# New order of all engines in a convolution, pooling, attention and experts kernel on one core

## The edit

- Every engine gets its order written out: an opening, a body for turns 2 to 5 that Python unrolls, and a closing part for groups 5 to 7 and the rest. There is no hardware loop. Conv0's tiles are placed singly among other products, and waits are written between them.
- rstd is split into a high and a low fp32r half (GpSimd, or VectorE for conv0), turned into rows by one product with the identity, copied by ScalarE (128 positions, 8 or 64 rows), and spread by one fp32r product with a selector for each block, in place of one fp32 product.
- PSUM: two banks for conv1 to conv3 (pA), one for the norms 1 and 2 (pV), two for conv0 (pZ, one of them shared with conv0's inputs), two for MLP and pooling (pM), one for attention and experts (pT). The first seven conv0 tiles of the kernel go to seven different banks.
- The experts' bias is stacked, high and low half in one product in place of two.
- SyncE no longer waits after each store for its end, and loads a group's experts as soon as the group before it is through its second layer.
- Products whose results nobody reads (idle_products, 128 x 512 fp32r) are put between the others from the last convolutions on.

```diff
+PICK = LOWBIAS + 1
+PICK0 = PICK + 4
+ZERO = PICK0 + 4 * PH
+NCONST = ZERO + 1
...
-        pF, pC = ps("pF"), [ps(f"pC{n}") for n in range(3)]
-        pM = [ps("pM0"), ps("pM1")]
-        pT = [ps("pT0"), ps("pT1")]
-        var_bank = {1: pC, 2: [pC[2]], 3: [pM[0]], 4: [pM[1]]}
-        late3, lateT = pC[1], (pC[0], pC[1])
+        pA, pV = [ps("pA0"), ps("pA1")], ps("pV")
+        pZ, pM, pT = [ps("pZ0"), ps("pZ1")], [ps("pM0"), ps("pM1")], ps("pT")
+        pF = pZ[1]
+        pFirst = [pZ[0], pA[0], pA[1], pV, pM[0], pM[1], pT, pZ[0]]
+        def zero(g, k, t):
+            return pFirst[t] if g == k == 0 else pZ[t % 2]
+        var_bank = {1: pV, 2: pV, 3: pM[0], 4: pM[1]}
+        pC3, pFT = pA[1], pM[1]
...
+            def load_experts(g):
+                sp.wait_ge(s_kept, 16 * 3)
+                need(sp, s_fp, 4 * g - 1)
+                for n in range(NR):
+                    x = sp.value_load(pick[0:1, g * NR + n:g * NR + n + 1], min_val=0, max_val=E)
+                    sp.dma_start(wr[:, n, :, :], a["sums"][bass.ds(x, 1), :, :, :].rearrange("e p l o -> (e p) l o"))\
+                      .then_inc(s_wr, 16)
+            def store(g):
+                sp.wait_ge(s_res, g + 1)
+                sp.dma_start(a["out"][g * GB:g * GB + GB, :, :].rearrange("b c n -> c b n"), res[:, :, :])\
+                  .then_inc(s_out, 16)
...
+            def idle_products(count, bank=pZ[0]):
+                for _ in range(count):
+                    mm(bank[:, :], wch[:, 0, :], wch[:, 0:4, :])
...
+            def turn0(g, k):
+                if g == k == 0:
+                    pe.wait_ge(s_pick, 4)
+                pe.wait_ge(s_rs0, 2 * g + k + 1)
+                mm(pF[0:8 * PH, 0:128], rst0s[:, :, :].rearrange("p l q -> p (l q)"), ident_r[:, :]).then_inc(s_rp0, 1)
+            def spread0(g, k):
+                pe.wait_ge(s_rt0, 2 * g + k + 1)
                 for b in range(4):
-                    m = mm(pF[0:KQ, 128 * b:128 * b + 128], rst0w[:, b, :], ident)
+                    m = mm(pF[0:KQ, 128 * b:128 * b + 128], sel0[0:KT0, b, :], rT0[0:KT0, :])
                 m.then_inc(s_rb0, 1)
...
-            def conv0(group, k, js, before):
-                if js[0] == 0:
-                    pe.wait_ge(s_xst, at(group, 2 * STACKED, STACKED * (k + 1)))
-                for j in js:
-                    if j >= 3:
-                        pe.wait_ge(s_h0l, at(group, 2 * PH, PH * k + j - 2))
-                    elif before and before[j]:
-                        n, value = before[j]
-                        pe.wait_ge(ns[n]["z"], value)
-                    mm(pC[j % 3][:, :], w0s[:, j % PT, :], xst[0:K0, j // PT, :]).then_inc(s_c0, 1)
+            def conv0(g, k, t):
+                if t == 0:
+                    pe.wait_ge(s_xst, STACKED * (2 * g + k + 1))
+                j = (2 + t) % PH
+                mm(zero(g, k, t)[:, :], w0s[:, j % PT, :], xst[0:K0, j // PT, :]).then_inc(s_c0, 1)
...
+            def turn(n, idx, buf=0):
+                pe.wait_ge(ns[n]["rstd"], idx)
+                mm(var_bank[n][0:8, 0:128], rsplit[n][buf][:, :, :].rearrange("p l b -> p (l b)"), ident_r[:, :])\
+                    .then_inc(ns[n]["rp"], 1)
+            def spread(n, idx, buf=0, blocks=4):
+                pe.wait_ge(ns[n]["rt"], idx)
                 for b in range(blocks):
-                    m = mm(bank[:, 128 * b:128 * b + 128], rstd[n][:, b:b + 1].to_broadcast([128, 128]), ident)
+                    m = mm(var_bank[n][:, 128 * b:128 * b + 128], sel[0:KT, b:b + 1].to_broadcast([KT, 128]), rT[n][buf][0:KT, :])
                 m.then_inc(ns[n]["rb"], 1)
-            def conv3(group, gc, bank=pM[0]):
-                pe.wait_ge(ns[2]["lo"], at(group, 2, 2))
-                pe.wait_ge(s_pad2, at(group, 2, 2))
-                if gc:
-                    pe.wait_ge(ns[4]["z"], at(gc, 1, 1))
...
+            def ffn_layer(g, l):
                 if l == 0:
-                    pe.wait_ge(s_wr, at(group, 16 * NR, 16 * NR))
-                wait_apart(pe, s_u, at(group, 3, l + 1))
-                p = pT[1 - l]
-                hot = onehot[:, off * NR:off * NR + NR] if i is None else onehot[:, bass.ds(i * NR + off * NR, NR)]
-                hot = hot.unsqueeze(2).to_broadcast([E, NR, TOK])
-                mm(p[:, :], brl[:, l, :], hot, True, False)
+                    pe.wait_ge(s_wr, 16 * NR * (g + 1))
+                pe.wait_ge(s_u, 3 * g + l + 1)
+                hot = onehot[:, g * NR:g * NR + NR].unsqueeze(2).to_broadcast([EB, NR, TOK])
+                mm(pT[:, :], brs[:, l, :], hot, True, False)
                 for n in range(NR):
                     w = slice(TOK * n, TOK * n + TOK)
-                    nc.tensor.matmul(p[:, w], wr[:, n, l, :], u[l][:, w], start=False, stop=False,
-                                     skip_group_check=True)
-                mm(p[:, :], brh[:, l, :], hot, False, True).then_inc(s_fp, 1)
-            def ffn_out(group):
-                pe.wait_ge(s_u, at(group, 3, 3))
+                    m = mm(pT[:, w], wr[:, n, l, :], u[l][:, w], False, n == NR - 1)
+                m.then_inc(s_fp, 1)
...
+            def opening():
+                quad_form(0, 0)
+                var0(0, 0)
+                turn0(0, 0)
+                spread0(0, 0)
+                pe.wait_ge(s_xs, 1)
+                quad_form(0, 1)
+                var0(0, 1)
+                turn0(0, 1)
+                conv0(0, 0, 0)
+                conv0(0, 0, 1)
+                conv0(0, 0, 2)
+                conv0(0, 0, 3)
+                conv0(0, 0, 4)
+                conv0(0, 0, 5)
+                conv0(0, 0, 6)
+                spread0(0, 1)
+                pe.wait_ge(s_h0l, 1)
+                conv0(0, 0, 7)
...
+            def body(i):
+                ga, gb, gc, gd, ge, gf, gg = (i - s for s in range(-1, 6))
+                conv1(gd, 1, 0, range(0, 4))
+                turn0(gc, 0)
+                if 0 <= gf < NG:
+                    queries(gf)
+                spread(1, 4 * gd + 2, 1)
+                if 0 <= ge < NG:
+                    turn(3, ge + 1)
+                spread0(gc, 0)
+                if 0 <= gf < NG:
+                    scores(gf)
+                if 0 <= ge < NG:
+                    spread(3, ge + 1)
+                conv1(gd, 1, 0, range(4, 8))
+                conv1(gd, 1, 1, range(0, 4))
+                pe.wait_ge(s_xs, 2 * gc + 1)
+                quad_form(gc, 1)
+                if 0 <= ge < NG:
+                    mlp1(ge, 0)
+                if 0 <= ge < NG:
+                    mlp1(ge, 1)
+                var(1, 4 * gd + 3)
+                conv1(gd, 1, 1, range(4, 8))
+                conv0(gc, 0, 0)
+                if 0 <= ge < NG:
+                    pe.wait_ge(s_g1, 4 * ge + 1)
+                    mlp1(ge, 2)
+                if 0 <= ge < NG:
+                    pe.wait_ge(s_g1, 4 * ge + 2)
...
+                idle_products(4)
+                var(4, 8, blocks=2)
+                idle_products(8)
+                turn(4, 8)
+                spread(4, 8, blocks=2)
+                idle_products(8)
+                ffn_out(6)
+                idle_products(4)
+                x_transposes(7)
+                idle_products(4)
+                queries(7)
+                idle_products(2)
+                scores(7)
+                idle_products(2)
+                pe.wait_ge(s_s, 8)
+                values(7)
+                idle_products(6)
+                e_transposes(7)
+                attend(7)
+                idle_products(12)
+                x2_transposes(7)
+                idle_products(2)
+                ffn_in(7)
+                idle_products(4)
+                ffn_layer(7, 0)
+                idle_products(4)
+                ffn_layer(7, 1)
+                idle_products(4)
...
+            def rows0(g, k):
+                sc.wait_ge(s_rp0, 2 * g + k + 1)
+                do(rT0[0:8 * PH, :], pF[0:8 * PH, 0:128], ACT.Copy).then_inc(s_rt0, 1)
+            def rows(n, idx, buf=0):
+                sc.wait_ge(ns[n]["rp"], idx)
+                do(rT[n][buf][0:8, :], var_bank[n][0:8, 0:128], ACT.Copy).then_inc(ns[n]["rt"], 1)
+            def relu0(g, k, t):
+                n = PH * (2 * g + k) + t
+                need(sc, s_tap, n + 1 - PH)
+                sc.wait_ge(s_c0, n + 1)
+                do(h0[:, 0, (2 + t) % PH, :, 1:1 + NW], zero(g, k, t)[:, :].rearrange("p (b w) -> p b w", b=2), ACT.Relu)\
+                    .then_inc(s_h0h, 1)
+            def squares(n, idx, src, buf=0, cols=512):
+                if n == 1 and idx % 2 == 0:
+                    sc.wait_ge(s_tap, PH * (idx // 2))
...
-            def spread_0(group, k):
-                V.tensor_copy(rst0w[:, :, :].rearrange("p b (j t) -> p (b j) t", t=RP),
-                              rstd0[:, :].unsqueeze(2).to_broadcast([128, 4 * PH, RP])).then_inc(s_rst0w, 1)
-            def scale_x(group, k):
-                ve.wait_ge(s_rb0, at(group, 2, k + 1))
```

(315 more changed lines are left out.)

2561 lines of the change are left out of this document (1786 added, 775 removed).

## What the kernel has to compute

```python
def _cnorm(x, g, b):
    m = jnp.mean(x, axis=1, keepdims=True)
    v = jnp.var(x, axis=1, keepdims=True, ddof=1)
    return (x - m) * jax.lax.rsqrt(v + EPS) * g[None, :, None] + b[None, :, None]
...
h = relu(_cnorm(_conv(x, conv0_w, conv0_b, 5, 3), n0_w, n0_b))
h = relu(_cnorm(_conv(h, conv1_w, conv1_b, 4, 2), n1_w, n1_b))
h = relu(_cnorm(_conv(h, conv2_w, conv2_b, 2, 1), n2_w, n2_b))
h = relu(_cnorm(_conv(h, conv3_w, conv3_b, 2, 1), n3_w, n3_b))
f = jnp.transpose(h, (0, 2, 1))
z = gelu(f @ mlp_w1 + mlp_b1)
z = gelu(z @ mlp_w2 + mlp_b2)
imp = sigmoid((z @ mlp_w3 + mlp_b3)[..., 0]) + TEMP
imp = imp / jnp.sum(imp, axis=1, keepdims=True) * (T / FACTOR)
cs = jnp.cumsum(imp, axis=1)
p = jnp.maximum(cs[:, :, None] - jnp.arange(Tn)[None, None, :], 0.0)
pc = jnp.pad(p, ((0, 0), (0, 0), (0, 1)))
d = pc[:, :, :-1] - pc[:, :, 1:]
wmat = d - jnp.pad(d, ((0, 0), (1, 0), (0, 0)))[:, :-1, :]
pooled = jnp.einsum('btn,btc->bnc', wmat, f)
h = relu(_cnorm(transpose(pooled), n4_w, n4_b))
...
# attention on layernorm(h), keys outside the 64 largest scores of a row masked to 0, added to h
scores = q @ k.T / sqrt(64)
thr = jax.lax.top_k(scores, 64)[0][..., -1:]
attn = softmax(scores * (scores >= thr))
h = h + (attn @ v) @ W_out + b_out
...
# two layers of a shared and a routed expert on layernorm(h), added to h
h2 = relu(shared + routed + h2)
```

## The kernel as it stood

| what | value |
|---|---|
| time, 3 runs | 893.04, 900.66, 903.78 us (median 900.66) |
| the profiled execution's own time | 895.69 us |
| its span in the trace | 893.9 us |
| mean granted TensorE clock | 0.859 |
| TensorE busy | 791.7 us (89%) |
| VectorE busy | 480.6 us (54%) |
| ScalarE busy | 321.2 us (36%) |
| GpSimd busy | 268.2 us (30%) |
| TensorE on the chain that ended last | 73% |
| 16 DMA engines, queue 1 | 10.9% |

### One profiled run, no edit

The page is one execution under the profiler, slowest core; times in us unless marked ns, Lnnn a source line. Parts: engine busy times, 40 slices in busy tenths (PEclk is TensorE's granted clock), DMA queues, the critical chain, the costliest instruction groups (busy, mean ns, idle before and its releaser), DMA issues.

```text
span 893.9 us, 13013 instructions
## 1 busy us (share of the span) xinstructions
PE 791.7 (89%) x3819; PEld 638.1 (71%) x3819; DVE 480.6 (54%) x1723; ACT 321.2 (36%) x564; POOL 268.2 (30%) x394
## 2 busy tenths in 40 slices
PE   3689899988998999899989999999989997896666
PEld 2468686877786878787868887887868785665454
DVE  4425426253778267725774377627782574328560
ACT  1132334333524353425352354345243433232211
POOL 3131342324332433234233423243324332310100
PEclk9988696988898999799988799699969997758555
DMA  5110140202010111001100111011101100001001
GB/s 157 33 33 9 63 136 1 81 5 69 11 33 2 33 54 33 1 24 44 31 21 8 30 47 33 1 32 53 33 1 32 53 25 0 1 19 36 0 29 31
DMA packets 27350, 29.93 MB, mean 33 GB/s; under 512 B 8025, under 2 KB 20713, under 8 KB 27041
## 3 DMA queue, kind: packets, MB, share of 16 engines
q1 hardware_dynamic: 27297, 29.37, 10.9%
HBM read 16.89 MB, written 3.28 MB: 23 GB/s over the span
## 4 chain that ended last, share of the span: by engine, by line
PE 73%; DVE 9%; issue 5%; POOL 4%; ACT 4%; DMA 2%; SPq 2%; DVEq 0%; ACTq 0%; POOLq 0%
PE pC L365 40%; PE pM L365 17%; PE pT L365 6%; PE pF L365 5%; PE pT L582 5%; DVE h L1037 2%; DVE y L1050 2%; POOL rstd L1326 1%; ACT y L732 1%; POOL h L1353 1%; DVE s L1170 1%; POOL h L1330 1%; DMA g<-in_wconv 1%; ACT h L732 1%; DVE g2sum L1077 1%
## 5 line engine op out<-in xcount | busy, mean ns | idle before, releaser
L365 PE MATMUL pC<-h,wch 128*128 128x512 f32 x648 | 228.0, 435 | 9.0 <-POOL h L1330 9.0
L365 PEld LDWEIGHTS pC<-h,wch 128*128 128x128 f32 x648 | 131.1, 208 | 38.0 <-POOL h L1353 8.4
L365 PE MATMUL pC<-h,wcl 128*128 128x512 f32 x324 | 136.6, 422 | 0.0
L1326 POOL TENSOR_TENSOR rstd<-vare,cst 128x4 f32<-128x4 f32 x64 | 64.3, 1005 | 187.6 <-DVE vare L1045 187.6
L1037 DVE SCALAR_TENSOR_TENSOR h<-pC,h 128x512 fp32r<-128x512 f32 x128 | 81.0, 684 | 41.4 <-ACT h L732 41.4
L732 ACT ACTIVATE y<-y,vec 128x512 f32<-128x512 f32 x64 | 50.3, 786 | 130.8 <-DVE y L1050 130.8
L365 PE MATMUL pC<-xst,w0s 101*128 101x512 f32 x128 | 66.7, 603 | 30.5 <-DMA xst<-xl 13.2
L732 ACT ACTIVATE y<-pC,cen 128x512 f32<-128x512 f32 x49 | 33.5, 683 | 155.1 <-PE pC L365 155.1
L732 ACT ACTIVATE h<-pC 128x512 fp32r<-128x512 f32 x128 | 69.0, 595 | 30.5 <-PE pC L365 30.4
L365 PEld LDWEIGHTS pC<-h,wcl 128*128 128x128 f32 x324 | 66.9, 206 | 17.3
L1050 DVE TENSOR_TENSOR y<-y,pC 128x512 f32<-128x512 f32 x49 | 33.6, 685 | 71.6 <-PE pC L365 71.6
(11 more groups left out here) (189 smaller groups left out, 1346.2 us busy)
## 6 DMA issues: line engine op xcount, KB each, us to landing
wr<-sums SPq DMA_DIRECT2D x64, 128.0 KB, 2.0
xst<-xh SPq DMA_DIRECT2D x68, 66.0 KB
xt<-in_x SPq DMA_DIRECT2D x18, 176.0 KB
xst<-xl SPq DMA_DIRECT2D x34, 66.0 KB
wr<-in_wr SPq DMA_DIRECT2D x2, 1024.0 KB, 5.6
sums<-wr SPq DMA_DIRECT2D x2, 1024.0 KB, 4.9
xst<-xh SPq DMA_DIRECT2D x34, 44.0 KB
g<-in_wconv SPq DMA_DIRECT2D x1, 1024.0 KB, 8.1
```

What stands on the lines that cost most here:

```text
L365: return nc.tensor.matmul(out, lhs, rhs, start=start, stop=stop)
L1326: return G.tensor_tensor(out, in_, cst[:, HALF:HALF + in_.shape[1]], ALU.pow)
```

## Timing with the edit

The changed kernel takes 776.41 us (median of 4 runs, 775.82 to 781.22) against 896.85 us before (891.24 to 903.78).

What follows compares the result with a forecast made beforehand. TensorE was taken to bound the kernel where the change acts. 900.7 - 45 - 33 + 12 - 4 - 3 - 16 = 812 us, stated as 820 us, between 782 and 868.

Steps and rivals of the forecast that it cites:

- the term of the hole: In the turns, conv0's tiles set singly: about 3 us idle and 4 us clock less a turn, 45 us over some seven.
- the give-back of 12 us: Before the spreads, two more GpSimd operations, a product and a ScalarE copy cost waits: 12 us lost over the kernel.
- 8 us that were added at the end without a term: Whole kernel: the sum of 812 us was raised to 820 us because not all gains overlap kindly.
- The feared case: Norms 1 and 2 on pV alone: longer rstd path, some 3 us at 48 tiles, shows; about 910 us; slower: 0.05.
- The cheaper spreads: Norm spreads as single fp32r products: about 91 us becomes about 45, 80 turning products return 10 to 12; 33 us gained.
- The one bias product of the experts: In the experts, a single bias product gives 4 us.
- The end: Serial end of 154 us: early expert fetching and idle products together take 16 us off.
- earlier transfers of the experts: Near the end, fetching the last experts early removes some 8 us.
- 8 from idle products: On the end's serial chain, idle products hold the clock up and give 8 us; top-k and layer norms stay.
- The opening: At the start, the wait of 13.2 us for the first stacked input shrinks a little, 3 us.

## Review

### Why the prediction was right and where it was wrong

The direction was right and the size wrong: 820 us were forecast, 782 at the lowest, and it is 776.4. The change is worth 120 us, 81 were forecast.

**The main cause.** The largest part of the gain is the new order of the products on TensorE, with conv0's results in PSUM banks of their own. It closes one hole in each turn of about 95 us, and with the hole the stretch of half clock behind it. One turn of a group took 94.9 us and takes 80.35. By the traces and one run, with the kernel before given 14 idle products a turn in its hole, this splits up as follows:

| term of a turn, us | before | after | less |
|---|---|---|---|
| TensorE idle | 4.55 | 0.20 | 4.4 |
| extra time of its products through the clock | 5.2 | 0 | 5.2 |
| its products at full clock | 85.2 | 80.15 | 5.0 |
| sum | 94.9 | 80.35 | 14.6 |

The middle row rests on that run: with only those useless products added, the granted clock of the old turn went from 0.93 to 1.00, the turn from 94.9 to 90.3 us, and the kernel from 899.1 to 880.5 us. The row is an estimate, and so is the 85.2: it is 5.2 or 5.8 by how the added products are counted. The other way round, putting conv0's tiles back into one run in four turns of the changed kernel, with the same work, brought the hole and a clock of 0.94 back and cost 33.5 us, 809.95 against 776.41.

Over six turns, from 163.8 to 727.8 us before and from 163.3 to 637.8 us after, 89.5 us are gained. TensorE's idle time falls by 20.8 us, and the mean clock rises from 0.92 to 0.99. The clock falls short of full speed by 0.08 x 564.0 - 0.01 x 474.5 = 40 us less; priced as in the five turns with the idle products, where 33 us of such shortfall (0.07 x 474.5) cost some 28 us of TensorE's time (453.5 us busy before, 441.7 with them, less 16.1 for the 70 added products), that is worth some 34 us, an estimate. Idle time and clock together are then some 55 of the 89.5 us.

Order and banks were not taken apart in full. Of the idle time of the old turn 1.9 us was a wait for a bank that conv0 shared with a norm, and with the new banks kept and only the order of conv0's tiles changed, the hole came back. So the order is needed; what the new banks would do in the old order was not tried. The written-out turns in place of the hardware loop were not tried alone either, but 4.4 of the 4.55 idle us of the old turn are waits for other engines' results, which leaves little for the loop.

**The step that failed** was the size of what the turns gain, first of all the term of the hole. The prediction named the hole and the low clock, but let a turn lose only 3 us of idle time and 4 us of clock, which it put at 45 us over some seven turns (7 x 7 would be 49). It kept back a share for holes that would stay; they did not stay (0.20 us a turn), except one behind a late input transfer. The turn lost 4.4 and 5.2 us, and six turns some 55 us, about 10 us more than the 45. The second part is the give-back of 12 us for the longer rstd path, which did not come. The third is 8 us that were added at the end without a term, from 812 to 820 us.

**Costs of the longer rstd path.** 12 us were given back for the waits of the two more GpSimd operations, the turning product and the copy. TensorE waited 21.5 us ahead of the old spreads (11.5 + 6.6 + 3.4) and waits 16.6 us ahead of turning products and spreads together (2.4 + 5.2 + 1.0 + 0.4 + 7.5 + 0.1), of which 7.4 are at the opening. The order puts other work between turning, copying and spreading. The feared case, one bank for all norms that shows a path of 3 us 48 times, did not come.

**The cheaper spreads** were put at 33 us net. TensorE's busy time for them was forecast well (45 us, it is 48.3, from 91.1), but the 80 turning products take 19.2 us, not 10 to 12, so that the net is 23.6 us. Part of that is the clock: in one turn of each kernel, where the spreads run at full clock, they take 10.3 us before and 6.3 with 2.2 for the turning products after, 1.8 us less, which would be some 14 us over eight groups. With the norms' spreads back in fp32 and the turning kept, the kernel took 796.4 us, 20.0 more. The one bias product of the experts saves 11.3 us of busy time, forecast 4 (19.0 us in 32 products before, 7.7 in 16 now); part of this is the clock again.

**The end** was right in sum and wrong in its reasons. 16 us were forecast, 15 measured from the last conv0 tile on (185.3 to 170.4). But 8 of them were to come from earlier transfers of the experts and 8 from idle products. Without the idle products the changed kernel took 796.9 us: they are worth 20.5 us, and its end is then 194.7 us, longer than that of the kernel before. The 8 us for the transfers had little to come from, as the kernel before waited for them only once, for 1.3 us:

```profile
PE pT L365 <- DMA wr<-sums: 1.3, 1, 1.3
```

TensorE now waits 14.8 us at one place for the last group's softmax behind its serial top-k. That two wrong halves add up to the right sum is luck. What the earlier transfers do alone was not tried.

**The opening** gained 2 us ahead of the first tile, 3 were forecast. The wait of 13.2 us for the first stacked input is gone, but others took its place (for the input's norm 7.4 and 3.6 us), and by the first sum over the MLP's second layer the kernels are level (163.8 and 163.3 us).

What stays open: the gain was forecast 40 us too small. Too small by 10 us was the term of the hole, by 12 the give-back, by 8 the addition at the end and by 7 the bias product; too large by 9 us were the spreads and by 1 each the end and the opening. That makes 26 us, so 14 us or more of the miss stand in none of these terms. With the fp32 spreads, the conv0 run in four turns or the missing idle products, each alone, the kernel loses 20.0, 33.5 and 20.5 us. Were they to add up, 46 of the 120 us would be left: the run brings the hole back in four of the turns only, and the rest of the orders was not taken apart.

### What to carry to other kernels

A hole in TensorE's queue is to be priced twice: by its idle time, and by the low clock of the busy stretch behind it, which here cost more than the hole (5.2 against 4.4 us a turn). Windows of some 10 us with the granted clock beside them show it where the page's means don't. To close it, put products that wait for evictions singly between long groups that wait for nothing. Where there is no useful work, as in a serial end, idle products into a free bank can pay: here 120 of them made the kernel 20 us faster. A longer chain for a cheaper product added no waits here, with other work put between its links, but its added products have to be paid (19.2 us for 80). And before a term for an earlier transfer goes into a sum, the view of waits says how much the engine waits for it: here 1.3 us, where 8 were hoped for.

### What was unexpected of the hardware

- No wait of over 2 us was needed for the clock to fall, and one was enough. In the hole of before the clock is 1.00 until 368 us and 0.50 from 369 us on: the wait of 1.87 us has then passed, that of 0.81 us has begun at 368.03 us, and that of 0.40 us comes later. In the changed kernel the one wait of 1.51 us near 537 us has no other beside it, and the clock is 0.87 from 539 to 540 us and 0.50 behind. But not every such wait does it: in the kernel before with idle products a wait of 1.2 us for rstd stands in each turn, with the clock at 1.00. The first two lines are of before, the others of the changed kernel:

```profile
366.00:368.00 2.00, 2.00 (x12) 1.35 (x10) 0.26 (x1) 2.00 (x6) 0.00 (x0) 1.00 0.01 4
369.00:370.00 1.00, 1.00 (x2) 0.41 (x2) 1.00 (x3) 0.33 (x1) 0.92 (x2) 0.50 0.00 0
...
537.00:539.00 2.00, 0.49 (x3) 0.17 (x2) 2.00 (x15) 1.20 (x2) 1.59 (x2) 1.00 0.18 56
540.00:541.00 1.00, 1.00 (x4) 0.90 (x5) 0.64 (x2) 0.00 (x0) 0.00 (x0) 0.50 0.42 127
```

- The window with the low clock looks full. At 540 us of the changed kernel TensorE is 12.00 of 12 us busy with 39 records at 0.73; the full windows of the turns at a clock of 1.00 hold 60 to 78. Busy share alone hides it. The count of records only hints at it, though: from 36 to 48 us a full window at 1.00 holds 39 records too, so the clock column decides.
- A spread product with 128 columns costs 0.16 us in fp32r (30.6 us for 192) and 0.29 us in fp32 (55.1 us for 192 products of two records): the number of records sets it, a record takes 0.14 to 0.16 us in either type.
